# Layer-0 edge stage: a quarter of the outer product written by ScalarE as sixteen scaled copies, and one sum of vector pieces moved to GpSimd

**Trace summary.** The page is one execution under the profiler, slowest core; times in us unless marked ns, Lnnn a source line. Parts: engine busy times, 40 slices in busy tenths (PEclk is TensorE's granted clock), DMA queues, the critical chain, the costliest instruction groups (busy, mean ns, idle before and its releaser), DMA issues. The chain is left out here.

```text
span 5423.3 us, 117757 instructions
## 1 busy us (share of the span) xinstructions
PE 4064.8 (75%) x29310; PEld 3600.6 (66%) x29310; DVE 4347.9 (80%) x13650; ACT 2817.3 (52%) x8333; POOL 3229.1 (60%) x2946
## 2 busy tenths in 40 slices
PE   5676888888888888868878875666888477775767
PEld 4665777676777776756668764666787466665656
DVE  6887999999999999977777757999443387776998
ACT  5675555555555555539965535666322133334665
POOL 1112888888788888850048766666465477773322
PEclk8776888888888888979988875666677588887998
DMA  7997111111111111106643436777343223324555
GB/s 203 197 198 164 34 35 35 35 34 35 34 35 34 35 35 35 22 22 213 223 110 60 60 44 215 245 246 245 82 56 55 35 42 42 41 38 157 190 196 173
DMA packets 673464, 540.96 MB, mean 100 GB/s; under 512 B 357300, under 2 KB 527612, under 8 KB 672942
## 3 DMA queue, kind: packets, MB, share of 16 engines
q1 hardware_dynamic: 587166, 463.39, 30.5%
q0 software_dynamic: 86032, 73.97, 9.2%
HBM read 291.83 MB, written 245.21 MB: 99 GB/s over the span
## 5 line engine op out<-in xcount | busy, mean ns | idle before, releaser
L308 ACT ACTIVATE d_H<-d_X,d_shift,d_rstd 128x96 f32<-128x96 f32 (+2 forms) x2352 | 905.5, 464 | 535.2 <-DVE d_shift L303 533.5
L489 PE MATMUL d_psV<-K,d_H 128*96 128x128 f32 (+1 forms) x1568 | 310.9, 332 | 579.1 <-ACT d_H L308 576.9
L698 POOL DMA_INDIRECT e_X<-x,e_index x392 | 437.2, 1115 | 497.0 <-DMA e_index<-idx 357.6
L1677 ACT COPY e_OT<-e_psZ 128x512 f32<-128x512 f32 (+1 forms) x980 | 535.6, 583 | 245.1 <-PE e_psZ L1789 236.5
L1897 DVE TENSOR_TENSOR e_prod<-e_T,e_ak 128x2048 f32<-128x2048 f32 x294 | 654.4, 2281 | 4.7 <-issue 4.5
L1920 DVE TENSOR_REDUCE e_R<-e_prod 128x32 f32<-128x2048 f32 x294 | 653.2, 2278 | 0.0
L489 PEld LDWEIGHTS d_psV<-K,d_H 128*96 128x96 f32 (+1 forms) x1568 | 188.2, 148 | 662.8 <-ACT d_H L308 517.7
L1655 POOL TENSOR_TENSOR e_outer_v<-e_ak 128x1024 f32<-128x1024 f32 x294 | 608.0, 2470 | 0.7 <-PE e_psZ L1789 0.7
L1632 POOL TENSOR_TENSOR e_outer_p<-e_XA 128x1024 f32<-128x1024 f32 x294 | 570.6, 1969 | 7.5 <-PE e_psZ L1789 5.6
L249 DVE BATCH_NORM_STATS2 d_bn<-d_X 128x6 f32<-128x160 f32 (+1 forms) x1568 | 415.2, 313 | 137.2 <-DMA d_X<-x 69.4
L520 PE MATMUL d_psO<-W,d_HvT 96*128 96x96 f32 (+1 forms) x2352 | 461.0, 334 | 0.0
(11 more groups left out here) (232 smaller groups left out, 11756.1 us busy)
## 6 DMA issues: line engine op xcount, KB each, us to landing
d_X<-x SPq DMA_DIRECT2D x388, 320.0 KB, 3.1
x<-d_Y SPq DMA_DIRECT2D x194, 320.0 KB, 8.1
p<-d_Y SPq DMA_DIRECT2D x97, 384.0 KB
d_Pt<-p SPq DMA_DIRECT2D x97, 384.0 KB, 3.5
t<-e_zero SPq DMA_DIRECT2D x97, 320.0 KB
d_T<-t SPq DMA_DIRECT2D x97, 320.0 KB, 3.1
out<-d_Y SPq DMA_DIRECT2D x97, 320.0 KB
e_EQ<-same SPq DMA_DIRECT2D x388, 64.0 KB, 1.8
```

Of the source, the lines that this page charges most:

```text
L308: return nc.scalar.activation(out_ap, in_ap, ACT.Relu, bias=self.shift[0:n, b, q:q + 1], scale=self.rstd[0:n, b, q:q + 1])
L489: nc.tensor.transpose(psV[0:96, b % 2, q * n:(q + 1) * n], H[0:n, b, q // 2, at:at + 96], ident[0:n, 0:n])
L698: return pool.indirect_dma_start(out=out_ap, out_offset=None, in_=tab, in_offset=bass.IndirectOffsetOnAxis(ap=index, axis=0))
L1677: nc.scalar.copy(OT[:, t.slot % 2, h, :, 0:n], psZ[:, (h + 1) % 2, :].rearrange("p (c q) -> p c q", c=4)[:, :, 0:n]).then_inc(q["half_out" ...
```

**Starting point.**

| | value |
|---|---|
| time, median of three runs | 5416.88 us (5410.95 to 5423.27) |
| the profiled execution's own time | 5425.09 us |
| its span | 5423.3 us |
| mean granted TensorE clock | 0.811 |
| busy share of the span: PE, DVE, ACT, POOL | 75%, 80%, 52%, 60% |

**Task.**

```python
h = jnp.maximum(_layernorm(x, axis=-1), 0.0)
x = x + _L0_gnn_ref(h, edge_index, edge_attr_4, ...)

def _L0_gnn_ref(node_features, edge_index, edge_attr_tensor, ...):
    ...
    a0 = agg[:, :64]
    a1 = agg[:, 64:].reshape(n, 32, 3)
    xs = node_features[:, :64]
    xv = node_features[:, 64:].reshape(n, 32, 3)
    u0 = jnp.einsum('nu,nv,uvw->nw', xs, a0, Wu_ss) * INV64 + jnp.einsum('nui,nvi,uvw->nw', xv, a1, Wu_vv) * (INV_SQRT3 * INV32)
    u1 = jnp.einsum('nu,nvi,uvw->nwi', xs, a1, Wu_sv) * INV_SQRT2048 + jnp.einsum('nui,nv,uvw->nwi', xv, a0, Wu_vs) * INV_SQRT2048
    u0 = u0 + xs @ Lu_s * INV8
    ...
    return node_features + upd
```

**Modification.** Two pieces of work go to other engines.

VectorE's outer product `outer_d`, one instruction of 1024 columns, becomes `outer_a`, sixteen ScalarE copies of 64 columns, each scaled by one value per partition. They are put in four groups of four between ScalarE's copies of halves. They read `a0` from SBUF, where `outer_d` read PSUM. The first addition of the vector pieces moves from VectorE to GpSimd, between its second and third product of `outer_v`. TensorE no longer waits for the outer product before it transposes `XA`.

```diff
--- before.py
+++ after.py
@@ -1581,7 +1581,7 @@
                 XA, XAT, U = sb("XA", [P, NB, 2, S]), sb("XAT", [P, 2, P]), sb("U", [P, 1024])
                 xs, a0 = XA[:, :, 0, :], XA[:, :, 1, :]
                 ak = sb("ak", [P, NB, 3, S])
-                outer_p, outer_d, outer_v = sb("outer_p", [P, PIECES, 1024]), sb("outer_d", [P, 1024]), sb("outer_v", [P, 3, 1024])
+                outer_p, outer_a, outer_v = sb("outer_p", [P, PIECES, 1024]), sb("outer_a", [P, 1024]), sb("outer_v", [P, 3, 1024])
 
                 OT = sb("OT", [P, 2, HALVES, 4, P])
                 MC, I2, U0T = sb("MC", [96, S]), sb("I2", [P, S]), sb("U0T", [P, P])
@@ -1590,7 +1590,7 @@
                 psZ, psU, psM = pb("psZ", [P, 2, 512]), pb("psU", [P, 512]), pb("psM", [P, 512])
                 q = {m: sem(f"{tag}_{m}") for m in (
                     "zero_set", "zm_pool", "zm_act", "zm_turned", "c_turned", "zmt_out", "ct_out", "message", "a_out",
-                    "xa_turned", "xat_out", "laid", "maps", "products", "u1", "piece", "dve_piece", "vv_product", "vv_part", "vv_sum",
+                    "xa_turned", "xat_out", "laid", "maps", "products", "u1", "piece", "act_piece", "vv_product", "vv_part", "vv_sum",
                     "half_turned", "half_out", "used", "ut_out", "folded", "u0")}
                 t3_zero, pe_passed = sem("t3_zero"), sem("e0_pe_passed")
                 block = ph.enter_context(nc.Block())
@@ -1654,6 +1654,10 @@
                             for i in range(3):
                                 nc.gpsimd.tensor_tensor(outer_v[0:n, i, :].rearrange("p (u v) -> p u v", v=V), repeat(ak[0:n, b, i, V:S], 2, V),
                                                         repeat(ak[0:n, b, i, 0:V], 1, V), ALU.mult).then_inc(q["vv_product"], 1)
+                                if i == 1:
+                                    pool.wait_ge(q["vv_product"], t.n * 3 + 2)
+                                    nc.gpsimd.tensor_tensor(outer_v[0:n, 0, :], outer_v[0:n, 0, :], outer_v[0:n, 1, :], ALU.add)\
+                                        .then_inc(q["vv_part"], 1)
                         t = tile(3)
                         if t:
                             n, b = t.rows, t.slot
@@ -1676,6 +1680,18 @@
                                 act.wait_ge(q["used"], t.n - 1)
                         nc.scalar.copy(OT[:, t.slot % 2, h, :, 0:n],
                                        psZ[:, (h + 1) % 2, :].rearrange("p (c q) -> p c q", c=4)[:, :, 0:n]).then_inc(q["half_out"], 1)
+
+                    def columns(t, first):
+
+                        n, b = t.rows, t.slot
+                        if first == 0:
+                            act.wait_ge(q["a_out"], t.n + 1)
+                            if positive((t.n - 1) * HALVES + 2):
+                                act.wait_ge(q["half_turned"], (t.n - 1) * HALVES + 2)
+                        for u in range(first, first + 4):
+                            ins = nc.scalar.activation(outer_a[0:n, S * u:S * u + S], a0[0:n, b, :], ACT.Copy, scale=xs[0:n, b, u:u + 1])
+                        if first == 12:
+                            ins.then_inc(q["act_piece"], 1)
 
                     def step(tile):
                         t4_, t5_, t6_ = tile(4), tile(5), tile(6)
@@ -1722,8 +1738,13 @@
                             if positive((t6_.n - (NB - 1)) * 16):
                                 act.wait_ge(e.added, (t6_.n - (NB - 1)) * 16)
                             nc.scalar.copy(e.R[0:n, b, 0:S], psU[0:n, P:P + S]).then_inc(q["u0"], 1)
+                        if t4_:
+                            columns(t4_, 0)
                         if t5_:
                             half(t5_, 4)
+                        if t4_:
+                            columns(t4_, 4)
+                        if t5_:
                             half(t5_, 5)
                         t = tile(3)
                         if t:
@@ -1735,7 +1756,7 @@
                             if positive((t.n - (NB - 1)) * 3):
                                 act.wait_ge(q["vv_product"], (t.n - (NB - 1)) * 3)
                             if positive(t.n - (NB - 1)):
-                                act.wait_ge(q["dve_piece"], t.n - (NB - 1))
+                                act.wait_ge(q["act_piece"], t.n - (NB - 1))
                             if positive((t.n - (NB - 1)) * 3):
                                 act.wait_ge(q["products"], (t.n - (NB - 1)) * 3)
                             z = Zm[0:n, b % 2, :]
@@ -1754,11 +1775,16 @@
                                 nc.scalar.activation(zi[:, i, 0:S], z[:, S:P], ACT.Copy, scale=e.EA[0:n, b, i:i + 1])
                             nc.scalar.activation(zi[:, :, S:96], zi[:, :, 96:P], ACT.Copy, scale=dist).then_inc(q["zm_act"], 1)
                         if t5_:
-                            for h in range(6, 8):
-                                half(t5_, h)
+                            half(t5_, 6)
+                        if t4_:
+                            columns(t4_, 8)
+                        if t5_:
+                            half(t5_, 7)
                         t = tile(2)
                         if t:
                             norm.root(act, t)
+                        if t4_:
+                            columns(t4_, 12)
                         if t5_:
                             for h in range(8, HALVES):
                                 half(t5_, h)
@@ -1774,8 +1800,8 @@
 
                         n = t.rows
                         if h < 2:
-                            pe.wait_ge(q["dve_piece"], t.n + 1)
-                            source = outer_d[0:n, :]
+                            pe.wait_ge(q["act_piece"], t.n + 1)
+                            source = outer_a[0:n, :]
                         elif h < 8:
                             pe.wait_ge(q["piece"], t.n * PIECES + h // 2)
                             source = outer_p[0:n, h // 2 - 1, :]
@@ -1847,7 +1873,6 @@
                         if t4_:
                             n, b = t4_.rows, t4_.slot
                             pe.wait_ge(q["a_out"], t4_.n + 1)
-                            pe.wait_ge(q["dve_piece"], t4_.n + 1)
                             pe.sem_inc(pe_passed, 1)
                             nc.tensor.transpose(psM[:, P:P + n], XA[0:n, b, :, :].rearrange("p c s -> p (c s)"), ident[0:n, 0:n])\
                                 .then_inc(q["xa_turned"], 1)
@@ -1901,16 +1926,6 @@
                         if t2:
                             dve.wait_ge(e.rows_in[t2.slot], (t2.turn + 1) * 32)
                             norm.statistics(dve, t2, [e.X[0:t2.rows, t2.slot, g, :] for g in range(2)])
-                        t4_ = tile(4)
-                        if t4_:
-                            n, b = t4_.rows, t4_.slot
-
-                            dve.wait_ge(q["a_out"], t4_.n + 1)
-
-                            if positive((t4_.n - 1) * HALVES + 2):
-                                dve.wait_ge(q["half_turned"], (t4_.n - 1) * HALVES + 2)
-                            nc.vector.tensor_tensor(outer_d[0:n, :].rearrange("p (u v) -> p u v", v=S), repeat(xs[0:n, b, 0:16], 2, S),
-                                                    repeat(psM[0:n, 2 * P:2 * P + S], 1, 16), ALU.mult).then_inc(q["dve_piece"], 1)
                         if t:
                             n, b = t.rows, t.slot
                             if positive((t.n - (NB - 1)) * 16):
@@ -1919,11 +1934,6 @@
                                 dve.wait_ge(q["products"], t.n * 3 + (i + 1))
                                 nc.vector.tensor_reduce(e.R[0:n, b, S + i:D:3], prod[0:n, i, :].rearrange("p (w k) -> p w k", w=V),
                                                         AX_X, ALU.add).then_inc(q["u1"], 1)
-
-                            if positive(t.n * 3 + 2):
-                                dve.wait_ge(q["vv_product"], t.n * 3 + 2)
-                            nc.vector.tensor_tensor(outer_v[0:n, 0, :], outer_v[0:n, 0, :], outer_v[0:n, 1, :], ALU.add)\
-                                .then_inc(q["vv_part"], 1)
                             if positive(t.n * 3 + 3):
                                 dve.wait_ge(q["vv_product"], t.n * 3 + 3)
                             dve.wait_ge(q["vv_part"], t.n + 1)
```

**Estimate beforehand.** The prediction took the TensorE-ScalarE loop to set the layer-0 pace: 17.5 plus 4.3 is 21.8 us a tile against 19.3, 2.5 us times 98 tiles, about +245 us. It forecast 5670 us, between 5540 and 5830.

**Outcome.** The kernel now needs 8.5% more time.

The changed kernel takes 5888.2 us (median of four runs, 5867.8 to 5890.6) where the kernel before, run beside it, takes 5420.1 us: a ratio of 1.0855, 95% interval 1.0841 to 1.0868. That is 468 us, or 4.8 us for each of the 98 tiles. The profiled execution has a span of 5886.7 us and a mean granted clock of 0.767, against 5423.3 us and 0.811.

The account below looks back on a forecast made before the run.

Parts of the forecast that it names:

- VectorE loses about 2.4 us a tile and no longer sets the pace: Layer-0 edge stage: the change takes 1.22 and 1.21 us a tile from VectorE, from 19.3 to about 15.4 us busy.
- GpSimd's addition: Layer-0 edge stage: 1024 columns added at 2.3 us a tile, bringing GpSimd from 16.0 to 18.3 us, still under 19.3.
- The scaled copies stretch the TensorE-ScalarE loop by 4.3 us: Sixteen copies, priced from three in 0.81 us, lie in ScalarE's nearly gapless stretch and add 4.3 us a tile.
- The loop without VectorE's waits: TensorE and ScalarE's loop in the layer-0 edge stage: 19.3 less 1.8 us of waiting for VectorE, 17.5 us a tile.
- may fall with the longer waits, which would add some more: TensorE's granted clock of 0.88 in the layer-0 edge stage may fall, adding some time; no size was given.
- strongest way to be faster: Copies fill ScalarE's waits; GpSimd's 18.3 us sets the pace, 1 us a tile less, about 5320 us; faster 0.09.

**Why the prediction was wrong: the direction and the loop were right, the clock was left without a price.**

The main cause of the 468 us is the place of the sixteen scaled copies. A tile's outer products go through TensorE in ten halves, 0 to 9: TensorE transposes a half into one of two PSUM banks, ScalarE copies it out, and then the bank is free again. The scaled copies stand between these copies in ScalarE's program, so TensorE waits; and behind these waits it runs at half clock, through the next messages and the contraction (its product of the copied halves with the weights). With the same sixteen copies moved into ScalarE's wait for the contraction the kernel took 5413 us instead of 5888, 0.9987 of the kernel before (0.9978 to 0.9997): the whole slowdown was gone, with the same work on every engine.

Step by step:

- **VectorE loses about 2.4 us a tile and no longer sets the pace.** Right. It was forecast at 15.4 us busy a tile; the 256 of 400 us busy, in tiles of about 24.1 us (97 steps between the first and the last GpSimd addition, at 523.6 and 2860.4 us), are 15.4 us.
- **GpSimd's addition was priced at 2.3 us and held to be off the path.** Right: it takes 2.36 us, twice VectorE's 1.21 us, and with it put back on VectorE and the copies left in place the kernel still took 5886 us.
- **The scaled copies stretch the TensorE-ScalarE loop by 4.3 us.** The mechanism was right, the size too large. At full clock the stretch from ScalarE's copy of the contraction to the end of the last half grew from 8.18 us (1204.15 to 1212.33 in the kernel before) to 11.70 us, 3.5 us and not 4.3: the price of one copy was taken from a group of three in 0.81 us, while sixteen in a row took 3.93 us, 0.25 us each, and short waits of ScalarE in the stretch were filled.
- **The loop without VectorE's waits was put at 17.5 us.** This was an average, 19.3 less 1.8, of steps at both clocks, and so 1.2 us too long as a base at full clock. At full clock and without a wait for VectorE the loop of the kernel before is 16.3 us (one copy of the contraction at 1204.15, the next at 1220.48).
- **TensorE's clock "may fall with the longer waits, which would add some more".** This is the step that failed. The sum had no number for it, and it turned out the largest term: 4.1 us in a step, as TensorE's part, from the end of the last half to the next copy of the contraction, took 12.21 us and, with the waits filled, 8.15 us. With matmuls put into TensorE's waits the granted clock of the stage rose from 0.74 to 0.97 and the kernel fell from 5888 to 5545 us, though it had more work.

With the measured terms the step is 16.3 us, plus 3.5 for the copies, plus 4.1 for the half clock: 23.9 us, which is what the timeline of the changed kernel shows (1214.41 to 1238.31 us). With each sixth step, which takes about 27 us, the mean over the stage is 24.0 us between two copies of the contraction; in the kernel before it was 19.2 us. The 4.8 us between them, 97 times, are the 468 us. The forecast had 17.5 plus 4.3, or 21.8 us. Its base was 1.2 us too long and its copies 0.8 us too dear, and it was luck that these two made up for half of the 4.1 us left out; the upper bound of 5830 us left room for only part of what was still missing.

The price of the half clock stood in the trace of the kernel before. Two of its steps, in the timeline of TensorE:

```profile
1212.38 1.16 PE L1819 MATMUL e_psZ<-e_EQ,e_Zm 128*128 128x128 f32 x8 [0.68 <-ACT e_OT L1677]
...
1229.52 1.96 PE L1789 MATMUL e_psZ<-K,e_outer_v 128*128 128x128 f32 x8 [3.74 <-DVE e_outer_v L1930]
...
1233.61 2.07 PE L1819 MATMUL e_psZ<-e_EQ,e_Zm 128*128 128x128 f32 x8 [2.13 <-issue]
```

After waits of 3.74 and 2.13 us the same eight matmuls took 2.07 us instead of 1.16. The second wait is not needed for it: one step before the first of these rows, at 1194.39 us, they took 2.08 us behind a wait of 3.74 us for VectorE's sum and then one of 0.68 us, the same 0.68 us as at 1212.38. In the kernel before this happened in about every other step (steps of 16.3 and of 20 to 21 us take turns for most of the stage; the mean clock was 0.88). The change makes TensorE wait three times between half 7 and the next messages, 2.71, 0.78 and 1.45 us in one step of its trace, at the same place in every step, and so the fall comes in every step: from 601.6 us to the end of the stage none of these message matmuls took less than 421 ns, where with the waits filled their median from 1000 to 1400 us is 275 ns. It also falls in the worst part of the step: during the messages, the first transposes and the contraction behind these waits ScalarE mostly waits for TensorE (busy 1.92 of 6.10 us). In the changed kernel the granted clock is 1.00 before the waits, 0.50 from 1226.1 to 1235.2 us and 1.00 again from there. The Trainium skill, "TensorE: Matmul & The Clock Gate", section "Part 1: The HAM clock gate", describes such a gate, which halves TensorE's clock when the engine is idle and opens again under work; the 1.00 and 0.50 of the short windows, and the run with the waits filled, agree.

Sixteen short instructions for one long one were dear in themselves: 3.93 us on ScalarE for what VectorE did in 1.22 us. The Trainium skill, "VectorE: DVE Perf Modes", section "The TRN2 errata", says that ScalarE pays 224 cycles at 1.2 GHz for each instruction that reads SBUF, besides one for each column; for 64 columns that is an estimate of 240 ns, or 3.84 us for sixteen, and the 3.93 us of the trace agree.

The prediction's strongest way to be faster, copies that fill waits so that GpSimd sets the pace at 18.3 us, came to pass only once the copies had been moved, and with less effect: the kernel then stayed at 19.2 us a tile, with GpSimd busy 376 of 400 us. The GpSimd addition alone, with the outer product left on VectorE, brought 0.2% (0.998, 0.997 to 0.9989). With the copies in idle time and the addition back on VectorE the kernel took 0.9921 of the time before (0.9905 to 0.9938), so the transfer to ScalarE is worth something in itself. Why that one stops at 5381 us is not settled: steps of 16.3 us and steps of 20 to 22 us still take turns, TensorE still waits 22.8 of 400 us for VectorE's sum, and VectorE now waits 36.9 of 400 us for ScalarE's root in the layer norm (10.8 us in the kernel before).

**What to carry to other kernels.**

Idle time of an engine is worth something only at the place where it lies: before work is moved to a half-idle engine, find in the timeline what it waits for and put the work right there in its program order; the same sixteen copies made the kernel 8.6% slower in one place and not at all in another. A loop between TensorE and the engine that frees its PSUM banks has to be priced at both clocks, part by part: a stretch added on the other engine gives TensorE longer waits, and what TensorE does next may then run at half clock. When an engine that sets the pace is relieved, look at the next one as well: here, with the copies moved, GpSimd took over the pace at almost the same value, busy 376 of 400 us.

**What the runs showed of the hardware that was not expected.**

- Extra matmuls made the kernel faster: 25 in the waits of each tile, 343 us less, by holding the granted clock at 0.97 instead of 0.74.
- The half clock cost more than the instructions that led to it: 4.1 us in a step against 3.5.
- On GpSimd the plain addition of 1024 columns (2.36 us) takes longer than the product of two broadcast operands of the same size (1.90 us for `outer_p`).
